# Attention stage of a hybrid layer: queries transposed once, the rows of the maxima transposed alone and placed by small DMAs

## The chip, the cores and the metric

One core of a Trainium2 chip runs the whole layer in one launch. The metric is device time in microseconds (us). The kernel before has a median of 642.3 us over three runs (640.35 to 645.07). The trace is of one profiled execution of it, which took 642.13 us.

## The reference

Four sequences of 256 tokens, 256 features each, go through four residual blocks: a state-space block, a mixture of experts, causal attention, and the same mixture of experts once more. Only attention bears on the change:

```python
q = (x @ wq.T).reshape(B, T, H, HD).transpose(0, 2, 1, 3)     # 32 heads of 8
k = (x @ wk.T).reshape(B, T, HKV, HD).transpose(0, 2, 1, 3)   # 8 key heads, each for 4 query heads
q = _apply_rope(q, cos, sin); k = _apply_rope(k, cos, sin)
scores = jnp.einsum('bhtd,bhsd->bhts', q, k) / math.sqrt(HD)
attn = jax.nn.softmax(scores + mask, axis=-1)                 # mask: causal
y = jnp.einsum('bhts,bhsd->bhtd', attn, v)
x = x + y.transpose(0, 2, 1, 3).reshape(B, T, D) @ wo.T
```

## The kernel before, in words

The stages follow one another with a barrier between them: state-space block, expert stage 1, `attention_stage` (from L569), expert stage 2. In attention each sequence `b` is cut into two tiles of 128 tokens (`t` or `tt` = 0, 1).

**Operands.** To keep float32 accuracy with bf16 matmuls, q and k are each split into three bf16 parts, and the products wanted are laid side by side along the contraction: a head has `ROWS` = 64 rows, of which `TYPES * HD` = 48 hold the parts. Three more rows (48 to 50) hold the negated row maximum of the query, again in three bf16 parts, against ones in the keys (L726), so that the score matmul gives "score minus maximum" at once. `qs` holds this with tokens on partitions. Two heads (128 rows) go through TensorE at a time (`pe.transpose`, L910), 16 pairs a tile.

**Twice through TensorE.** The maxima must be known before they can be put in. So the queries are transposed first with zeros in the three rows (pieces `qTa`: two a tile, eight transposes each, then one ScalarE copy of 128x1024 from PSUM into `qTa`, L855). With them the pieces `max0` (8 for tile 0) and `max1` (16 for tile 1) compute all scores with queries on partitions, and VectorE takes the maximum of each row (L774, L776). After the last of them VectorE splits the maxima into three parts and writes these into `qs` (L781 to L787). Then the same queries are transposed once more, now with the maxima (pieces `qTb`: two a tile, eight transposes and one copy each, into `qTb`, L855). The score blocks read `qTb` and `kz` (L935).

**Score blocks.** A sequence has `NU` = 24 blocks (8 for tile 0, 16 for tile 1), 96 in all: one or two matmuls (L935, L939), one exponential on ScalarE (L863), and every fourth block a group of value matmuls (L954). The first block of a tile waits for the tile's `qTb` (L932).

**Order.** Each engine runs a list written out by hand: slot `g` = -1, 0, 1, ... has score block `g`, and the pieces of the table `FRONT` (L657) that are due in it. These prepare sequence 0 (nearly all in slot -1) and, during the blocks of a sequence, the next one. TensorE does in a slot: the score block, the first piece, the value group, the other pieces, the tails (output transposes and the output projection). ScalarE: the exponential, then its copies of the slot. VectorE: its pieces, the normalisation, the tails. Each engine works strictly in that order, so what stands behind a wait waits too. Pieces go through a ring of four PSUM buffers (`FB`, L886). `qTb` of sequence 0 is in slot -1 for tile 0, with the first two `max1` pieces behind it, and in slot 7 for tile 1, whose first score block is in slot 8. For the later sequences it is five or more slots ahead of its first score block: slots 19 and 26 for sequence 1, with its blocks in 24 and 32; 34, 36 and 45, 46 for sequence 2, blocks in 48 and 56; 59, 61 and 68 (twice) for sequence 3, blocks in 72 and 80.

SyncE, which issues DMAs on its queue (SPq), has nothing to do in the attention stage.

Of the kernel before, what the change touches and what calls it, by code (L numbers as in the profile page):

```python
# [568 lines left out]
def attention_stage(nc, x, W, tag):  # L569


    with ExitStack() as ctx:
# [52 lines left out]
        rows_ready = sem("rows_ready")  # L625
        max_rows_ready = [sem(f"max_rows_ready{t}") for t in range(TS)]
        scores_ready = sem("scores_ready")
# [23 lines left out]
        def two_to_a_slot(first, count):  # L651
# [16 lines left out]
             [2, 3, 3, 4, 4, 5, 5, 6]),  # L668
            ("qTb", 0, "act", [-1, -1], [19, 19], [10, 12], [11, 13]),
            ("max1", 1, "dve", two_to_a_slot(-1, 16), two_to_a_slot(18, 16),  # L670
             [8, 9, 9, 10, 11, 11, 12, 13, 13, 14, 15, 15, 16, 16, 16, 17],
             [7, 8, 8, 9, 10, 10, 11, 12, 12, 13, 14, 14, 15, 16, 16, 17]),
            ("qTb", 1, "act", [7, 7], [26, 26], [21, 22], [20, 20]),
        ]
# [32 lines left out]
        def _(dve):  # L707
# [23 lines left out]
            def front(n):  # L731
# [6 lines left out]
                if kind == "qkv":  # L738
# [28 lines left out]
                    dve.tensor_copy(qs[:, t, :, 5 * HD:6 * HD], parts[:, 2, 0:H * HD].rearrange("p (h d) -> p h d", d=HD)).then_inc(dve_done, own.step())  # L767
                    dve.memset(qs[:, t, :, TYPES * HD:TYPES * HD + 3], 0.0).then_inc(dve_done, own.step())
                    kp = parts[:, :, H * HD:QK].rearrange("p r (h d) -> p h r d", d=HD)
# [7 lines left out]
                if (kind == "max0" and m == G * REP // 2 - 1) or (kind == "max1" and m == G * REP - 1):  # L777

                    at = TYPES * HD
                    dve.wait_ge(tk, no)  # L780
                    dve.tensor_scalar(qs[:, t, :, at], top[:, t, :], -1.0, None, ALU.mult).then_inc(dve_done, own.step())  # L781
                    dve.wait_ge(dve_done, own.n)
                    dve.scalar_tensor_tensor(rest[:, :], top[:, t, :], -1.0, qs[:, t, :, at], ALU.mult, ALU.subtract).then_inc(dve_done, own.step())
                    dve.wait_ge(dve_done, own.n)
                    dve.tensor_copy(qs[:, t, :, at + 1], rest[:, :]).then_inc(dve_done, own.step())
                    dve.wait_ge(dve_done, own.n)
                    dve.tensor_tensor(qs[:, t, :, at + 2], rest[:, :], qs[:, t, :, at + 1], ALU.subtract).then_inc(max_rows_ready[t], 1)  # L787

# [36 lines left out]
        def _(act):  # L825
            def copy_q1(n):

                kind, b, t = SEQ[n][:3]
                if kind == "qkv":
                    act.wait_ge(parts_ready, TS * b + t + 1)  # L830
                    if b >= 1:
                        act.wait_ge(front_in_psum, place("qTb", b - 1, t, 1) + 1)
                    q1 = parts[:, 0, 0:H * HD].rearrange("p (h d) -> p h d", d=HD).unsqueeze(2).broadcast_to([P, H, 3, HD])
                    act.activation(qs[:, t, :, 0:3 * HD].rearrange("p h (r d) -> p h r d", d=HD), q1, ACT.Copy).then_inc(q1_copied, 1)

            def front(n):
                kind, b, t, m, who, _ = SEQ[n]
                if who != "act":
                    return
                src = pf[n % FB]  # L840
                act.wait_ge(front_in_psum, n + 1)
                tk = take_no(n)[0]
                if kind in ("kT", "qTb") and b >= 2:

                    act.wait_ge(scores_ready, (b - 1) * NU)
                if kind == "xnT":
                    act.activation(xnT[:, :, t * P:(t + 1) * P], src[:, 0:KD * P].rearrange("p (k n) -> p k n", k=KD), ACT.Copy).then_inc(tk, 1)
                if kind == "kT":
                    act.wait_ge(blank, 1 + 2 * (b % 2))
                    kT = src[:, 0:G * P // 2].bitcast(BF16).rearrange("p (g n) -> p g n", g=G)  # L850
                    act.activation(kz[b % 2][0:ROWS, :, 0, t * P:(t + 1) * P], kT[0:ROWS], ACT.Copy).then_inc(kz_half, 1)
                    act.activation(kz[b % 2][ROWS:P, :, 1, t * P:(t + 1) * P], kT[ROWS:P], ACT.Copy).then_inc(tk, 1)
                if kind in ("qTa", "qTb"):
                    dst = qTa if kind == "qTa" else qTb[b % 2][:, :, :, :].rearrange("p g i n -> p (g i) n")
                    act.activation(dst[:, 8 * m:8 * m + 8, t * P:(t + 1) * P], src[:, :].bitcast(BF16).rearrange("p (g n) -> p g n", g=8), ACT.Copy).then_inc(tk, 1)  # L855

# [22 lines left out]
        def _(pe):  # L879
            ident = C["ident"]  # L880

            def front(n):
# [12 lines left out]
                if kind == "kT":  # L895
# [3 lines left out]
                    for g in range(G):  # L899
                        mm = pe.transpose(out[:, g * P:(g + 1) * P], ks[:, t, 2 * g:2 * g + 2, :].rearrange("p h r -> p (h r)"), identb[:, :])  # L900
                if kind in ("qTa", "qTb"):
                    if kind == "qTa":
                        pe.wait_ge(rows_ready, TS * b + t + 1)
                        pe.wait_ge(q1_copied, TS * b + t + 1)
                    else:
                        pe.wait_ge(max_rows_ready[t], b + 1)
                    out = dst[:, :].bitcast(BF16)
                    for g in range(8):
                        w = 8 * m + g
                        mm = pe.transpose(out[:, g * P:(g + 1) * P], qs[:, t, 2 * w:2 * w + 2, :].rearrange("p h r -> p (h r)"), identb[:, :])  # L910
                if kind == "max0":
# [3 lines left out]
                    for w in range(2):  # L915
                        pair = 2 * m + w
                        out = dst[:, w * 256:(w + 1) * 256]
                        pe.matmul(out, qTa[:, pair, 0:P], kz[b % 2][:, pair // REP, :, 0:P], start=True, stop=False)
                        mm = pe.matmul(out, identb[:, :], hide[:, :, :], start=False, stop=True)  # L919
                if kind == "max1":  # L920
                    if m == 0:
                        pe.wait_ge(*take_no(place("qTa", b, 1, 1)))
                    pe.matmul(dst[:, :], qTa[:, m, P:2 * P], kz[b % 2][:, m // REP, :, :], start=True, stop=False)
                    mm = pe.matmul(dst[:, :].rearrange("p (h s) -> p h s", h=2)[:, :, P:2 * P], identb[:, :], hide[:, :, :], start=False, stop=True)  # L924
                mm.then_inc(front_in_psum, 1)

            def scores(g):
                b = g // NU
                tt, kv, sbk = BLOCKS[g % NU]
                if (kv, sbk) == (0, 0):  # L930

                    pe.wait_ge(*take_no(place("qTb", b, tt, 1)))  # L932
                if g >= SB:
                    pe.wait_ge(probs_ready, g - SB + 1)
                mm = pe.matmul(sT[g % SB][:, :], kz[b % 2][:, kv // 2, kv % 2, sbk * P:(sbk + 1) * P],  # L935
                               qTb[b % 2][:, kv // 2, :, tt * P:(tt + 1) * P], start=True, stop=(sbk < tt))
                if sbk == tt:
# [910 lines left out]
```

## Time and profile before

| what | value |
|---|---|
| median of three runs | 642.3 us |
| the profiled execution | 642.13 us, of which the span is 640.3 us |
| TensorE matmul busy (PE) | 533.3 us, 83% of the span |
| VectorE busy (DVE) | 313.1 us, 49% |
| ScalarE busy (ACT) | 274.2 us, 43% |
| attention stage | about 312 to 508.7 us from the span's start |

In all views times are microseconds from the start of the span. PE is TensorE's matmul side, PEld its weight loads, SPq SyncE's queue. A matmul's duration is from its start to its modelled end; matmuls overlap, so the pace of a group is its whole length divided by its number. The bracket at the end of a timeline row is the idle time of the engine before the row and what ended it. In the rows of stretches each engine has its busy time with the number of instructions, then TensorE's granted clock (1.00 is 2.4 GHz, 0.50 is 1.2 GHz), DMA share and GB/s.

### The profile page before, as it was taken

To read this page: it belongs to the slowest core of one execution; us is meant where nothing else is said; L and a number is where in the kernel's file an instruction comes from. 1 tells how busy PE (TensorE), PEld (TensorE's weight loads), DVE (VectorE), ACT (ScalarE), POOL (GpSimd) and SP (SyncE) were. 2 spreads that over 40 slices of the span, in tenths; PEclk is the share of its full clock that TensorE was granted. 3 is DMA by queue.
4 is the path that set the end of the run, shared out by engine and by line. 5 is a ranking of instruction groups with operands and counts; after the bars stand their busy time and mean duration, and the time that the engine had idled before them with its cause. 6 is when DMAs were issued, how large, how long until landed. Compare 5 with 4: busy or idle time off the path is not lost. (4 is left out here: it accounts for less than half of the span.)

```text
span 640.3 us, 10391 instructions
## 1 busy us (share of the span) xinstructions
PE 533.3 (83%) x3928; PEld 303.6 (47%) x3936; DVE 313.1 (49%) x791; ACT 274.2 (43%) x470; POOL 155.3 (24%) x152
## 2 busy tenths in 40 slices
PE   4987799989679999996267797997988599999992
PEld 3754455554335565643134454544532246566551
DVE  3555486856436122222668777867743335122222
ACT  1865254533223283211044665765675242571120
POOL 6561547467212340003400000000000105230004
PEclk9999699999879999999569998998999999999997
DMA  6007710000076222101000000000000001331004
GB/s 221 1 24 249 305 25 13 25 8 25 6 325 263 99 91 75 42 17 54 28 2 1 1 1 1 1 2 0 1 1 2 2 1 57 92 100 45 29 26 131
DMA packets 23845, 38.30 MB, mean 60 GB/s; under 512 B 4464, under 2 KB 20592, under 8 KB 23408
## 3 DMA queue, kind: packets, MB, share of 16 engines
q1 hardware_dynamic: 22256, 33.38, 14.8%
q0 software_dynamic: 1536, 4.20, 2.1%
q8 instruction: 35, 0.57, 0.4%
q14 instruction: 18, 0.15, 0.1%
HBM read 25.63 MB, written 9.83 MB: 55 GB/s over the span
## 5 line engine op out<-in xcount | busy, mean ns | idle before, releaser
L863 ACT ACTIVATE att_probs<-att_sT 128x512 f32<-128x512 f32 x96 | 56.2, 598 | 34.9 <-PE att_sT L939 28.3
L453 PE MATMUL ffn_pd<-down_sb,ffn_hT 128*128 128x256 f32 x256 | 61.3, 382 | 2.8 <-ACT ffn_hT L398 2.7
L438 PE MATMUL ffn_gu<-gate_up_sb,ffn_xgT 128*128 128x512 f32 x128 | 58.4, 599 | 0.0
L438 PE MATMUL ffn_gu<-gate_up_sb,ffn_xnT 128*128 128x512 f32 x128 | 58.0, 596 | 0.0
L393 ACT ACTIVATE ffn_sg<-ffn_gu 128x512 f32<-128x512 f32 x36 | 21.7, 603 | 73.4 <-PE ffn_gu L438 61.4
L453 PEld LDWEIGHTS ffn_pd<-down_sb,ffn_hT 128*128 128x128 f32 x256 | 46.4, 190 | 13.9 <-issue 5.3
L250 DVE COPY ffn_xgT<-ffn_px 128x256 f32<-128x256 f32 x20 | 8.5, 425 | 77.4 <-PE ffn_px L527 77.4
L398 ACT ACTIVATE ffn_hT<-ffn_pt 128x512 f32<-128x512 f32 x36 | 21.5, 597 | 57.5 <-PE ffn_pt L550 57.5
L256 DVE TENSOR_TENSOR ffn_h<-ffn_sg,ffn_gu 128x512 f32<-128x512 f32 x36 | 24.7, 685 | 43.8 <-ACT ffn_sg L393 43.7
L776 DVE TENSOR_REDUCE att_top<-att_pf 128x2 f32<-128x512 f32 x64 | 40.5, 684 | 7.3 <-PE att_pf L924 6.9
L224 POOL DMA_INDIRECT ffn_yback<-slots_y,ffn_slot x16 | 15.8, 986 | 109.5 <-DMA slots_y<-ffn_yout 105.2
L935 PE MATMUL att_sT<-att_qTb,att_kz 128*128 128x512 bf16 x96 | 36.6, 386 | 5.5 <-ACT att_probs L863 3.0
L1599 PE MATMUL ssd_pseg<-ssd_spread,for_ssd_sb 128*128 128x512 f32 x64 | 34.6, 628 | 1.7 <-POOL ssd_spread L1221 1.7
L1221 POOL TENSOR_TENSOR ssd_spread<-ssd_dAq,for_ssd_sb 128x512 f32<-128x512 f32 x32 | 33.3, 1048 | 8.7 <-PE ssd_pseg L1599 8.5
L438 PEld LDWEIGHTS ffn_gu<-gate_up_sb,ffn_xnT 128*128 128x128 f32 x128 | 23.1, 190 | 24.7 <-issue 24.7
L438 PEld LDWEIGHTS ffn_gu<-gate_up_sb,ffn_xgT 128*128 128x128 f32 x128 | 23.0, 190 | 23.3 <-issue 23.0
L212 POOL DMA_INDIRECT slots_x<-ffn_xscaled,ffn_slot x16 | 18.6, 1162 | 50.5 <-DVE ffn_xscaled L332 46.2
L699 POOL TENSOR_TENSOR att_rstd<-att_vareps,common_sb 128x2 f32<-128x2 f32 x4 | 2.8, 701 | 115.3 <-DVE att_vareps L711 115.3
L1300 DVE SCALAR_TENSOR_TENSOR ssd_conv<-ssd_pf,for_ssd_sb,ssd_conv 128x255 f32<-128x255 f32 (+2 forms) x60 | 26.1, 477 | 8.6 <-ACT ssd_conv L1442 7.8
L1483 ACT ACTIVATE ssd_pseg<-ssd_pseg 128x512 f32<-128x512 f32 x32 | 18.8, 586 | 26.2 <-PE ssd_pseg L1599 26.2
L1370 DVE TENSOR_TENSOR ssd_mixes<-ssd_pseg,ssd_cbm 128x512 f32<-128x512 f32 x32 | 21.9, 686 | 15.0 <-ACT ssd_pseg L1483 14.9
L774 DVE TENSOR_REDUCE att_top<-att_pf 128x4 f32<-128x512 f32 x32 | 20.9, 687 | 13.6 <-PE att_pf L919 13.3
(287 smaller groups left out, 1051.2 us busy)
## 6 DMA issues: line engine op xcount, KB each, us to landing
gate_up_sb<-gate_up SPq DMA_DIRECT2D x1, 6144.0 KB, 22.1
down_sb<-down SPq DMA_DIRECT2D x1, 4096.0 KB, 21.0
gate_up_sb<-gate_up SPq DMA_DIRECT2D x1, 3072.0 KB, 11.7
ffn_xg<-slots_x SPq DMA_DIRECT2D x20, 128.0 KB, 2.1
slots_y<-ffn_yout SPq DMA_DIRECT2D x20, 128.0 KB, 1.7
slots_x<-zeros SPq DMA_DIRECT2D x1, 2176.0 KB, 8.8
gate_up_sb<-ssd_xdt SPq DMA_DIRECT2D x128, 16.0 KB, 1.8
ffn_rest_x<-slots_x SPq DMA_DIRECT2D x14, 128.0 KB, 2.4
```

Source lines behind the costliest of these rows:

```text
L256: dve.tensor_tensor(h[u][:, :], sg[u][:, :], gu[u][:, FI:], ALU.mult).then_inc(h_ready, 1)
L393: act.activation(sg[u][:, :], gu[u][:, 0:FI], ACT.Silu).then_inc(silu_ready, 1)
L398: act.activation(hT[(u + 1) % 2][:, :, :], pt[:, :].rearrange("p (k n) -> p k n", k=KF), ACT.Copy).then_inc(hT_ready, 1)
L438: mm = pe.matmul(gu[u][:, cols], lhsT(k), W["gate_up"][:, e, k, cols], start=(k == 0), stop=(k == KD - 1))
L453: mm = pe.matmul(pd[:, 0:D], hT[u][:, k, :], W["down"][:, e, k, :], start=(k == 0), stop=(k == KF - 1))
L776: dve.tensor_reduce(top[:, 1, 2 * m:2 * m + 2], src[:, :].rearrange("p (h s) -> p h s", h=2), AX.X, ALU.max).then_inc(tk, 1)
L863: act.activation(probs[g % PB][:, :], sT[g % SB][:, :], ACT.Exp).then_inc(probs_ready, 1)
L935: mm = pe.matmul(sT[g % SB][:, :], kz[b % 2][:, kv // 2, kv % 2, sbk * P:(sbk + 1) * P], qTb[b % 2][:, kv // 2, :, tt * P:(tt + 1) * P], s ...
L1221: pool.tensor_tensor(spread[c % 3][:, :, :], dAq[:, c % CPT, c // CPT, :].unsqueeze(2).broadcast_to([P, HG, Q]), C["tri"].unsqueeze(1).bro ...
L1300: ins = dve.scalar_tensor_tensor(conv[:, m, k:], src[:, i * L:(i + 1) * L - k], C["conv_w"][:, m * TAPS + PAD - k:m * TAPS + PAD - k + 1], ...
L1370: dve.tensor_tensor(mix[m % (2 * CPT)], pseg[m % 2][:, :].rearrange("p (h t) -> p h t", t=Q), cbm[m // NCH % 2][:, m % NCH, :].unsqueeze(1 ...
L1599: pe.matmul(pseg[m % 2][:, :], C["behind"], spread[m % 3][:, :, :].rearrange("p h t -> p (h t)"), start=True, stop=True).then_inc(seg_read ...
```

## The change

`qTa` and the two `qTb` become two buffers `qT`, by the sequence's parity. The pieces `qTa` fill them (still with zeros in the three rows, which are now cleared once, at L723, and no longer per tile), and both the maxima and the score blocks read them. The pieces `qTb` go. In their place stands one piece `rows` per tile: VectorE writes the three parts of the maxima into `max_parts` (128 tokens x 96), TensorE transposes that once, ScalarE copies 96x128 out of PSUM into `max_rows`, and SyncE issues six DMAs a tile. Each takes 16 of the 96 partitions, 256 bytes of each, and lays them into one partition of `qT`, in 16 pieces. The first score block of a tile waits until all six have landed.

```diff
-        qTa = sb("qTa", [P, G * REP, L], BF16)
-        qTb = [sb(f"qTb{i}", [P, G, REP, L], BF16) for i in range(2)]
+        qT = [sb(f"qT{i}", [P, G * REP, L], BF16) for i in range(2)]
+        max_parts = sb("max_parts", [P, 3, HALF, G * REP], BF16)
+        max_rows = sb("max_rows", [3 * H, TS, P], BF16)
...
-            ("qTb", 0, "act", [-1, -1], [19, 19], [10, 12], [11, 13]),
+            ("rows", 0, "act", [-1], [19], [11], [12]),
...
-            ("qTb", 1, "act", [7, 7], [26, 26], [21, 22], [20, 20]),
+            ("rows", 1, "act", [7], [26], [21], [20]),
...
+        @block.sync
+        def _(sp):
+            for b in range(B):
+                for t in range(TS):
+                    sp.wait_ge(*take_no(place("rows", b, t, 0)))
+                    for r in range(3 * HALF):
+                        row = ROWS * (r % HALF) + TYPES * HD + r // HALF
+                        sp.dma_start(qT[b % 2][row:row + 1, :, t * P:(t + 1) * P],
+                                     max_rows[G * REP * r:G * REP * (r + 1), t, :]).then_inc(max_rows_placed[t], 16)
...
-                    dve.memset(qs[:, t, :, TYPES * HD:TYPES * HD + 3], 0.0).then_inc(dve_done, own.step())
...
+                    if TS * b + t >= 1:
+                        dve.wait_ge(front_in_psum, place("rows", *divmod(TS * b + t - 1, TS), 0) + 1)
+                    mp = [max_parts[:, c, :, :].rearrange("p h w -> p w h") for c in range(3)]
...
-                    dve.tensor_tensor(qs[:, t, :, at + 2], rest[:, :], qs[:, t, :, at + 1], ALU.subtract).then_inc(max_rows_ready[t], 1)
+                    dve.tensor_tensor(mp[2], rests, mp[1], ALU.subtract).then_inc(max_parts_ready, 1)
...
-                        act.wait_ge(front_in_psum, place("qTb", b - 1, t, 1) + 1)
+                        act.wait_ge(front_in_psum, place("qTa", b - 1, t, 1) + 1)
...
-                if kind in ("kT", "qTb") and b >= 2:
+                if kind in ("kT", "qTa") and b >= 2:
                     act.wait_ge(scores_ready, (b - 1) * NU)
...
+                if kind == "rows":
+                    if b >= 1:
+                        act.wait_ge(max_rows_placed[t], 16 * 3 * HALF * b)
+                    act.activation(max_rows[:, t, :], src[0:3 * H, 0:P // 2].bitcast(BF16), ACT.Copy).then_inc(tk, 1)
...
+                if kind == "rows":
+                    pe.wait_ge(max_parts_ready, TS * b + t + 1)
+                    mm = pe.transpose(dst[0:3 * H, 0:P // 2].bitcast(BF16), max_parts[:, :, :, :].rearrange("p c h w -> p (c h w)"), identb[:, :])
...
-                    pe.wait_ge(*take_no(place("qTb", b, tt, 1)))
+                    pe.wait_ge(max_rows_placed[tt], 16 * 3 * HALF * (b + 1))
...
-                               qTb[b % 2][:, kv // 2, :, tt * P:(tt + 1) * P], start=True, stop=(sbk < tt))
+                               qT[b % 2][:, REP * (kv // 2):REP * (kv // 2) + REP, tt * P:(tt + 1) * P], start=True, stop=(sbk < tt))
```

## Rows read from the trace of the kernel before

**Rows 1.** The page's 40 slices of the span, TensorE's busy tenths.

```profile
PE   4987799989679999996267797997988599999992
```

**Rows 2.** The chain that ended last, in order of time: its first engine work.

```profile
508.77 0.18 DVE ffn_vareps L230
```

**Rows 3.** Stretches of the attention stage (columns as said above).

```profile
343.30:376.00 32.70, 28.02 (x203) 15.56 (x204) 24.55 (x65) 22.53 (x36) 0.69 (x1) 1.00 0.01 1
...
394.20:398.20 4.00, 3.57 (x27) 2.63 (x28) 2.57 (x9) 2.24 (x4) 0.00 (x0) 0.57 0.00 0
...
442.30:446.40 4.10, 4.10 (x20) 2.95 (x18) 2.33 (x5) 0.95 (x2) 0.00 (x0) 0.58 0.00 0
446.40:472.40 26.00, 24.82 (x188) 12.75 (x189) 18.11 (x39) 17.27 (x27) 0.00 (x0) 1.00 0.00 1
```

**Rows 4.** Transposes, copies (ns min/median/max), one pair of qTb pieces, one fill.

```profile
L910 PE MATMUL att_pf<-att_identb,att_qs x256: 216/219/314, 325.3 to 472.4; 128*128 128x128 bf16 x128
...
L855 ACT ACTIVATE att_qTb<-att_pf x16: 1018/1018/1058, 341.4 to 472.6; 128x1024 bf16<-128x1024 bf16 x16
...
L851 ACT ACTIVATE att_kz<-att_pf x8: 573/588/590, 329.0 to 450.1; 64x512 bf16<-64x512 bf16 x8
...
378.05 1.05 PE L910 MATMUL att_pf<-att_identb,att_qs 128*128 128x128 bf16 x16
...
359.04 0.14 DVE L768 MEMSET att_qs<- 128x96 bf16 x1
```

**Rows 5.** Timeline, sequence 0, tile 0: last maxima, qTb, first score block.

```profile
340.28 0.30 DVE L787 TENSOR_TENSOR att_qs<-att_rest,att_qs 128x32 bf16<-128x32 f32 x1
340.73 1.05 PE L910 MATMUL att_pf<-att_identb,att_qs 128*128 128x128 bf16 x16 [2.49 <-DVE att_qs L787]
343.37 0.39 PE L935 MATMUL att_sT<-att_qTb,att_kz 128*128 128x512 bf16 x1 [0.93 <-ACT att_qTb L855]
344.97 7.30 DVE L776 TENSOR_REDUCE att_top<-att_pf 128x2 f32<-128x512 f32 x12
```

**Rows 6.** Timeline, sequence 0, tile 1: the same three steps.

```profile
355.06 0.30 DVE L787 TENSOR_TENSOR att_qs<-att_rest,att_qs 128x32 bf16<-128x32 f32 x1
355.51 1.05 PE L910 MATMUL att_pf<-att_identb,att_qs 128*128 128x128 bf16 x16 [0.56 <-DVE att_qs L787]
358.14 0.39 PE L935 MATMUL att_sT<-att_qTb,att_kz 128*128 128x512 bf16 x1 [1.58 <-ACT att_qTb L855]
```

**Rows 7.** SyncE's DMAs elsewhere: SBUF to SBUF (L1190), and one weight load.

```profile
L1190 SPq DMA_DIRECT2D gate_up_sb<-ssd_xdt x128: 507/591/1883, 32.1 to 162.5; - x128
...
DMA to landing us min/median/max: 1.7/1.8/3.7
...
32.09 18.45 SPq L1190 DMA_DIRECT2D gate_up_sb<-ssd_xdt  x28
...
180.18 0.43 SPq L1766 DMA_DIRECT2D qkv_sb<-qkv  x1
180.66 0.46 SPq L1767 DMA_DIRECT2D wo_sb<-wo  x1
```

**Rows 8.** Timeline of TensorE: first work after two long idle stretches.

```profile
393.66 0.39 PE L923 MATMUL att_pf<-att_kz,att_qTa 128*128 128x512 bf16 x1 [1.75 <-DVE att_top L776]
442.07 0.27 PE L918 MATMUL att_pf<-att_kz,att_qTa 128*128 128x256 bf16 x1 [2.07 <-ACT att_qTa L855]
```

**Rows 9.** Timeline around the qTb pieces of sequences 1 to 3.

```profile
382.29 2.04 DVE L776 TENSOR_REDUCE att_top<-att_pf 128x2 f32<-128x512 f32 x3 [0.73 <-PE att_pf L924]
...
396.69 1.66 PE L910 MATMUL att_pf<-att_identb,att_qs 128*128 128x128 bf16 x16 [0.37 <-DVE att_qs L787]
...
433.43 0.49 DVE L744 TENSOR_TENSOR att_ropeA<-att_pf,for_att_sb 128x320 f32<-128x320 f32 x1 [3.10 <-PE att_pf L894]
...
472.64 1.02 ACT L855 ACTIVATE att_qTb<-att_pf 128x1024 bf16<-128x1024 bf16 x1 [0.53 <-PE att_pf L910]
...
474.21 0.39 PE L935 MATMUL att_sT<-att_qTb,att_kz 128*128 128x512 bf16 x1 [0.74 <-ACT att_probs L863]
```

More of the change, by code:

```diff
@@ L625, in attention_stage @@
         rows_ready = sem("rows_ready")
-        max_rows_ready = [sem(f"max_rows_ready{t}") for t in range(TS)]
+        max_parts_ready = sem("max_parts_ready")
+        max_rows_placed = [sem(f"max_rows_placed{t}") for t in range(TS)]
         scores_ready = sem("scores_ready")
@@ L777, in front @@
                 if (kind == "max0" and m == G * REP // 2 - 1) or (kind == "max1" and m == G * REP - 1):
-                    at = TYPES * HD
                     dve.wait_ge(tk, no)
-                    dve.tensor_scalar(qs[:, t, :, at], top[:, t, :], -1.0, None, ALU.mult).then_inc(dve_done, own.step())
+                    if TS * b + t >= 1:
+                        dve.wait_ge(front_in_psum, place("rows", *divmod(TS * b + t - 1, TS), 0) + 1)
+                    mp = [max_parts[:, c, :, :].rearrange("p h w -> p w h") for c in range(3)]
+                    tops = top[:, t, :].rearrange("p (w h) -> p w h", h=HALF)
+                    rests = rest[:, :].rearrange("p (w h) -> p w h", h=HALF)
+                    dve.tensor_scalar(mp[0], tops, -1.0, None, ALU.mult).then_inc(dve_done, own.step())
                     dve.wait_ge(dve_done, own.n)
-                    dve.scalar_tensor_tensor(rest[:, :], top[:, t, :], -1.0, qs[:, t, :, at], ALU.mult, ALU.subtract).then_inc(dve_done, own.step())
+                    dve.scalar_tensor_tensor(rests, tops, -1.0, mp[0], ALU.mult, ALU.subtract).then_inc(dve_done, own.step())
                     dve.wait_ge(dve_done, own.n)
-                    dve.tensor_copy(qs[:, t, :, at + 1], rest[:, :]).then_inc(dve_done, own.step())
+                    dve.tensor_copy(mp[1], rests).then_inc(dve_done, own.step())
                     dve.wait_ge(dve_done, own.n)
-                    dve.tensor_tensor(qs[:, t, :, at + 2], rest[:, :], qs[:, t, :, at + 1], ALU.subtract).then_inc(max_rows_ready[t], 1)
+                    dve.tensor_tensor(mp[2], rests, mp[1], ALU.subtract).then_inc(max_parts_ready, 1)
             def tail(g):
@@ L852, in front @@
                     act.activation(kz[b % 2][ROWS:P, :, 1, t * P:(t + 1) * P], kT[ROWS:P], ACT.Copy).then_inc(tk, 1)
-                if kind in ("qTa", "qTb"):
-                    dst = qTa if kind == "qTa" else qTb[b % 2][:, :, :, :].rearrange("p g i n -> p (g i) n")
-                    act.activation(dst[:, 8 * m:8 * m + 8, t * P:(t + 1) * P], src[:, :].bitcast(BF16).rearrange("p (g n) -> p g n", g=8), ACT.Copy).then_inc(tk, 1)
+                if kind == "qTa":
+                    act.activation(qT[b % 2][:, 8 * m:8 * m + 8, t * P:(t + 1) * P], src[:, :].bitcast(BF16).rearrange("p (g n) -> p g n", g=8),
+                                   ACT.Copy).then_inc(tk, 1)
+                if kind == "rows":
+                    if b >= 1:
+                        act.wait_ge(max_rows_placed[t], 16 * 3 * HALF * b)
+                    act.activation(max_rows[:, t, :], src[0:3 * H, 0:P // 2].bitcast(BF16), ACT.Copy).then_inc(tk, 1)
             for g in SLOTS:
@@ L900, in front @@
                         mm = pe.transpose(out[:, g * P:(g + 1) * P], ks[:, t, 2 * g:2 * g + 2, :].rearrange("p h r -> p (h r)"), identb[:, :])
[L901 to L906, printed above, removed]
+                if kind == "rows":
+                    pe.wait_ge(max_parts_ready, TS * b + t + 1)
+                    mm = pe.transpose(dst[0:3 * H, 0:P // 2].bitcast(BF16), max_parts[:, :, :, :].rearrange("p c h w -> p (c h w)"), identb[:, :])
+                if kind == "qTa":
+                    pe.wait_ge(rows_ready, TS * b + t + 1)
+                    pe.wait_ge(q1_copied, TS * b + t + 1)
                     out = dst[:, :].bitcast(BF16)
@@ L917, in front @@
                         out = dst[:, w * 256:(w + 1) * 256]
-                        pe.matmul(out, qTa[:, pair, 0:P], kz[b % 2][:, pair // REP, :, 0:P], start=True, stop=False)
+                        pe.matmul(out, qT[b % 2][:, pair, 0:P], kz[b % 2][:, pair // REP, :, 0:P], start=True, stop=False)
                         mm = pe.matmul(out, identb[:, :], hide[:, :, :], start=False, stop=True)
@@ L922, in front @@
                         pe.wait_ge(*take_no(place("qTa", b, 1, 1)))
[L923 removed]
+                    pe.matmul(dst[:, :], qT[b % 2][:, m, P:2 * P], kz[b % 2][:, m // REP, :, :], start=True, stop=False)
                     mm = pe.matmul(dst[:, :].rearrange("p (h s) -> p h s", h=2)[:, :, P:2 * P], identb[:, :], hide[:, :, :], start=False, stop=True)
```

## The prediction

> **What bounds the kernel now.** I read the page first, then the chain of waits, then the attention stage by stretches, then the timelines around each piece that goes. The 40 slices show TensorE busy nearly everywhere, also in the slices of attention [rows 1]. The chain that ended last begins with work at 508.77 us, the first step of the second expert stage [rows 2]: a barrier stands there, so whatever ends attention earlier or later moves all that follows by the same amount, and the expert stages don't change. Inside attention no single engine rules. In the first 33 us of score blocks TensorE is busy 28.0, VectorE 24.6, ScalarE 22.5; late in the stage (446.4 to 472.4) TensorE is busy 24.8 of 26 [rows 3]. So time taken off TensorE counts in most places, time taken off ScalarE only where TensorE waits for it, and a new wait in TensorE's order counts in full, since everything on TensorE stands behind it.
>
> **What goes.** Half of the 256 transposes at L910 are `qTb`, and 16 copies of 1.02 us [rows 4]. Sixteen transposes take 1.05 us from first start to last end; as each ends 0.22 after its start, the pace is (1.05 - 0.22) / 15 = 0.055 us, and a tile's sixteen hold TensorE for about 0.9 us. Over eight tiles that is 7.1 us of TensorE and 16 x 1.02 = 16.3 us of ScalarE. VectorE loses eight fills of 0.14 us [rows 4]; they lie in a row of short copies, and I count them as nothing (at most 1.1 us).
>
> **What comes.** One transpose a tile (0.06 us of TensorE, 0.22 to its end), and one ScalarE copy of 128 columns. From 512 columns in 0.59 us and 1024 in 1.02 [rows 4] a column costs 0.85 ns and the rest 0.15 us, so it takes about 0.26 us. VectorE's four steps keep their sizes, with another stride; no row shows that stride, and as the sizes stay I see no gain in it; I bound it by nothing and by as much again (L787 takes 0.30 us [rows 5], so about 1 us a tile), and take nothing. VectorE's new wait is for the previous tile's transpose, many slots back, and should be over before it is reached. ScalarE's two changed waits (queries of the sequence two before read, previous rows placed) are for things long done as well.
>
> Then the DMAs: six a tile, 48 in all, on a queue that has nothing else in this stage. The nearest row is the SBUF-to-SBUF DMA of L1190. Twenty-eight in succession fill 18.45 us, so they follow one another at 0.66 us; each lands 1.8 us after its own issue starts [rows 7]. The issue itself takes that time (median 0.59): it is the queue's pace and not a wait for data. Weight loads follow at 0.48 us (180.18, 180.66). I take 0.64, near the L1190 rows, with 0.48 as the low end and 0.9 as the high one, for a longer issue among the six (the longest row is 1.88). So the sixth is issued 5 x 0.64 = 3.2 us after the first and lands at 3.2 + 1.8 = 5.0 us, from 4.2 to 6.3.
>
> The Trainium skill speaks to this in "DMA: Bandwidth & Descriptors", section "Issuing engines are not separate DMA queues": what it takes the sequencer to initiate a DMA is usually small beside the DMA itself. Here the row has 0.6 against 1.8 us for one DMA, and 3.2 against 1.8 for six, so the rows of this trace disagree; by the rule the six would land little more than 1.8 us after the first issue, which is the first rival below.
>
> **Where those 5 us show.** For sequences 1 to 3 the `rows` pieces stand four to thirteen slots ahead of their first score block. The tightest is sequence 1, tile 0, slot 19 against 24: the eight blocks of sequence 0's tile 0 take 343.37 to 358.14 [rows 5, 6], 1.85 us each, so five slots are about 9 us. Five microseconds are hidden there. For sequence 0 nothing hides them.
>
> *Tile 0.* The maxima are ready at 340.58, and the transpose starts at 340.73 [rows 5]. Now: transposed at 340.95, copied at about 341.3, sixth DMA landed at 346.3. The score block, which started at 343.37 [rows 5], starts 2.9 us later. Behind it in TensorE's order stand the `max1` pieces from the third on, and VectorE, which reduces them without a break from 344.97 [rows 5], gets them later by the same; the two pieces ahead of the wait run 0.9 us earlier, which gains nothing.
>
> *Tile 1.* Maxima at 355.36, transpose at 355.51 [rows 6]; landed at 355.73 + 0.3 + 5.0 = 361.05, against 358.14 for the block now: 2.9 us again. Behind it stand the next sequence's projection, value group and transposes, on which VectorE and ScalarE wait.
>
> *The clock.* TensorE would stand idle for 4.5 and 5.3 us. In this stage the granted clock fell to 0.57 and 0.58 (mostly the lower level of 1.2 GHz) for about 4 us each [rows 3], right behind idle stretches of 1.75 and 2.07 us [rows 8], though not behind the 2.49 us before 340.73 [rows 5]. I expect a fall behind each new wait. A stretch of 4 us at 0.57 does 4 x 0.43 = 1.7 us of work less; part of it falls where VectorE is the slower one anyway, so I take 1.3 at each place, between nothing and 2.
>
> Loss: 2 x 2.9 + 2 x 1.3 = 8.4 us, between 2 x 2.1 = 4.2 (0.48 pace, no fall of the clock) and 2 x (4.2 + 2) = 12.4.
>
> **What is regained in sequences 1 to 3**, tile by tile, by what stands behind the pieces [rows 9]. Sequence 1, tile 0: VectorE waits 0.73 for TensorE at 382.29, so 0.73 of the 0.9. Tile 1: at 396.69 the sixteen take 1.66 at the low clock; what follows moves up by some 1.4 there, worth 0.7 at full speed. Sequence 2: of each tile's two pieces the first stands where TensorE next waits for VectorE anyway, the second counts, 0.45 each (at 433.43 VectorE waits 3.10 us for TensorE); the same in sequence 3, tile 0: 3 x 0.45 = 1.35. Sequence 3, tile 1: ScalarE copies at 472.64 stand between two exponentials, and TensorE waits for the exponential at 474.21; without copies and transposes that block could start at about 472.65, so 1.5. Sum: 0.73 + 0.7 + 1.35 + 1.5 = 4.3 us, between 2 (only the waits seen) and 7 (six tiles at 0.9 in full, and 1.5).
>
> **Sum.** 642.13 (span 640.3, and 1.8 around it) + 8.4 - 4.3 = 646.2, so 646 us. The profiled execution lies 0.2 us under the median of the runs, so the same number stands against both.
>
> **Rivals.**
>
> *The six DMAs overlap, and the wait is no longer than now.* It holds if 16 short descriptors are issued much faster than the 0.66 us of the row: the break-even with today's two waits is a sixth landing 2.1 us after the first issue, a pace of 0.06. For it: the transfers are a quarter of L1190's bytes. Against: weight loads of many times the bytes have 0.48, so the pace doesn't follow size. Then only the gain is left: 642.13 - 4.3 = 637.8, and with the high gain of 7 us 635.1.
>
> *Nothing is regained and the clock makes it worse.* TensorE's transposes were covered everywhere by VectorE's chain (it waits in both directions all through the stage), and the two new idle stretches each bring a full slow one, 2.9 + 1.7 each: 642.13 + 9.2 = 651.3. It decides against my forecast from the point where less than about 2 us is regained. For it: VectorE is nearly as busy as TensorE at the start of the stage [rows 3]. Against: 433.43, 382.29 and 474.21, where others wait for TensorE or for the copies [rows 9].
>
> *ScalarE was the real bound.* It gets 16.3 - 8 x 0.26 = 14.2 us back. If its order set the pace, between 7 and 14 us would come back; at 10 the time is 642.1 + 8.4 - 10 = 640.5. Against it: TensorE is busy 24.8 of 26 us late in the stage [rows 3].
>
> **How the numbers follow.** Forecast, 641 to 649 around 646: 0.58. DMAs overlap (637.8): 0.13. Nothing regained (651): 0.2. ScalarE (640.5): 0.09. The range is 638.5 to 651: low end where the first rival starts to hold, high end short of the worst sum, 642.1 + 12.4 - 2 = 652.5. About 1% (6.4 us) is what a measurement of this kernel can tell from no change; faster than 635.7 needs the first rival with the high gain: 0.05. Slower than 648.6 is most of the second rival, and the forecast with long issues: 0.25. Within: 0.70.
>
> **What would show it.** In the changed profile: SPq with six issues a tile, 0.5 to 0.65 us apart, landing 1.8 us after; score block 0 about 5 us behind the small copy, and score block 8 as well, TensorE idle before each, named as waiting for a DMA; a granted clock under 1 right behind. In sequences 1 to 3 no TensorE wait for these DMAs, and attention from the end of sequence 0's blocks shorter by about 4 us. I am wrong if TensorE waits under 3 us at those two blocks, if a later block waits for rows, or if sequences 1 to 3 give back nothing or more than 7 us.

## The result, and the profile after

The kernel after takes 647.66 us (median of eight runs, 645.58 to 650.38) beside 641.14 us for the kernel before in the same series (eight runs, 637.95 to 645.07). The ratio is 1.0103, 95% interval 1.0071 to 1.0134, so it is 6.5 us slower; the forecast was 646.0, range 638.5 to 651.0. The runs of one kernel scatter by 2 to 8 us and a trace shows one of them, after's the longest of eight (650.38 us, span 648.6), e1's the longest of eleven (642.11), e5's, e8's and e9's the second shortest of twelve (637.12, 640.04, 635.70), so trace and median are both given.

From the page of the kernel after, the busy times and TensorE's 40 slices:

```profile
PE 534.6 (82%) x3816; PEld 300.5 (46%) x3816; DVE 313.2 (48%) x783; ACT 261.5 (40%) x462; POOL 155.1 (24%) x152
...
PE   4986999987689999993467497997998599999992
```

ScalarE has 12.7 us less work (274.2 before). TensorE has 128 transposes less and 8 more, and yet 1.3 us more busy time (533.3 before): part of its work ran at a lower clock. Its slice from 357 to 373 us fell from 7 to 4 tenths [rows 1]. The chain that ended last starts its engine work at the same place as before [rows 2], 7.39 us later:

```profile
516.16 0.18 DVE ffn_vareps L230
```

The timeline of the kernel after, first at tile 0 of sequence 0, answering to [rows 5], then at tile 1, answering to [rows 6]:

```profile
339.03 0.30 DVE L804 TENSOR_TENSOR att_max_parts<-att_rest,att_max_parts 128x32 bf16<-128x32 f32 x1
339.48 0.23 PE L924 MATMUL att_pf<-att_identb,att_max_parts 128*96 128x128 bf16 x1 [2.63 <-DVE att_max_parts L804]
...
339.75 0.27 ACT L876 ACTIVATE att_max_rows<-att_pf 96x128 bf16<-96x128 bf16 x1 [5.63 <-PE att_pf L924]
...
340.05 3.95 SPq L705 DMA_DIRECT2D att_qT<-att_max_rows  x6
...
345.24 0.61 PE L956 MATMUL att_sT<-att_qT,att_kz 128*128 128x512 bf16 x1 [4.82 <-DMA att_qT<-att_max_rows]
...
346.95 0.69 DVE L788 TENSOR_REDUCE att_top<-att_pf 128x2 f32<-128x512 f32 x1 [3.91 <-PE att_pf L945]
...
358.38 0.31 DVE L804 TENSOR_TENSOR att_max_parts<-att_rest,att_max_parts 128x32 bf16<-128x32 f32 x1
...
358.83 0.23 PE L924 MATMUL att_pf<-att_identb,att_max_parts 128*96 128x128 bf16 x1 [0.54 <-DVE att_max_parts L804]
...
359.39 4.29 SPq L705 DMA_DIRECT2D att_qT<-att_max_rows  x6
...
364.91 0.61 PE L956 MATMUL att_sT<-att_qT,att_kz 128*128 128x512 bf16 x1 [5.85 <-DMA att_qT<-att_max_rows]
```

The steps are to be followed as a chain: maxima ready at 339.33, transposed, copied in 0.27, six issues in 3.95 and 4.29 us, and the first score block 5.19 and 5.52 us after the first issue. TensorE stands idle for 4.82 and 5.85 us, named as waiting for the DMA, and VectorE, which needs the `max1` pieces behind that wait, for 3.91. The first score block itself takes 0.61 us instead of 0.39 [rows 5]: it already runs at the lower clock.

The line of the DMAs (durations in ns, least, median, most), answering to [rows 7]:

```profile
L705 SPq DMA_DIRECT2D att_qT<-att_max_rows x48: 502/589/1594, 340.0 to 482.1; - x48
...
DMA to landing us min/median/max: 1.7/1.8/2.8
```

In the view of waits (line, releaser, idle time, how many, the longest) only two of the eight tiles wait for these DMAs, both in sequence 0:

```profile
PE att_sT L956 <- DMA att_qT<-att_max_rows: 10.7, 2, 5.9
```

Stretches of the kernel after, answering to [rows 3] (the granted clock is the third column from the end):

```profile
341.60:348.40 6.80, 3.16 (x9) 1.34 (x10) 2.07 (x4) 0.60 (x1) 0.67 (x1) 0.51 0.02 4
348.40:362.00 13.60, 10.12 (x58) 5.08 (x55) 12.09 (x28) 5.78 (x12) 0.00 (x0) 1.00 0.01 2
362.10:368.90 6.80, 3.99 (x13) 1.57 (x13) 1.35 (x8) 1.26 (x2) 0.00 (x0) 0.51 0.01 2
...
403.00:409.80 6.80, 5.96 (x29) 3.93 (x27) 2.18 (x8) 4.31 (x7) 0.00 (x0) 0.51 0.03 5
...
512.30:522.50 10.20, 5.99 (x21) 4.23 (x22) 4.82 (x17) 1.90 (x4) 1.64 (x1) 0.50 0.00 2
```

The first and third are the expected falls to 1.2 GHz around the two waits. The fourth is the fall of before at 394.20 [rows 3], grown from about 4 to nearly 7 us. The last begins in the last steps of attention, where before had the full clock:

```profile
500.00:510.00 10.00, 4.38 (x23) 1.56 (x20) 2.66 (x8) 2.28 (x4) 0.94 (x1) 1.00 0.01 2
```

To see where the time went, the attention stage is cut at the first score blocks of the tiles. Each length below is the difference of two starts in the timeline (the first score block of a tile is a row of L935 or L956; "max" is the end of L787 or L804 at tile 0 of sequence 0, 340.58 in before and 339.33 in after; "end" is the `ffn_vareps` row). The experiments that follow are in the same table; all are lengths in us of one profiled execution each.

| kernel | max to 0 | 0 to 8 | 8 to 24 | 24 to 32 | 32 to 48 | 48 to 56 | 56 to 72 | 72 to end | sum |
|---|---|---|---|---|---|---|---|---|---|
| before | 2.78 | 14.78 | 30.45 | 22.24 | 22.39 | 20.66 | 20.90 | 33.98 | 168.2 |
| after | 5.90 | 19.67 | 31.75 | 23.37 | 21.45 | 20.65 | 19.11 | 34.92 | 176.8 |
| e1 | 2.78 | 14.78 | 29.81 | 23.44 | 21.44 | 20.63 | 19.11 | 34.92 | 166.9 |
| e2 | 5.85 | 19.98 | 32.32 | 22.11 | 22.38 | 20.67 | 20.89 | 33.98 | 178.2 |
| e3 | 6.77 | 17.43 | 29.79 | 20.94 | 21.45 | 20.63 | 19.12 | 34.92 | 171.1 |
| e4 | 4.56 | 18.08 | 31.44 | 23.27 | 21.45 | 20.63 | 19.12 | 34.93 | 173.5 |
| e5 | 8.77 | 10.28 | 30.10 | 21.46 | 21.46 | 18.96 | 19.12 | 33.99 | 164.1 |
| e6 | 9.22 | 10.92 | 31.97 | 21.63 | 22.40 | 20.67 | 20.90 | 33.99 | 171.7 |
| e7 | 9.22 | 10.92 | 31.31 | 21.47 | 21.45 | 18.96 | 19.13 | 33.99 | 166.5 |
| e8 | 3.99 | 16.94 | 31.25 | 21.40 | 21.44 | 18.95 | 19.11 | 33.98 | 167.1 |
| e9 | 3.99 | 13.20 | 30.88 | 20.94 | 21.44 | 20.63 | 19.11 | 33.98 | 164.2 |
| e10 | 3.77 | 15.14 | 31.95 | 22.31 | 22.38 | 20.66 | 20.90 | 33.98 | 171.1 |
| e11 | 2.78 | 14.77 | 29.80 | 20.94 | 21.44 | 21.21 | 19.11 | 33.98 | 164.0 |
| e12 | 4.12 | 12.79 | 30.85 | 20.96 | 21.44 | 21.21 | 19.12 | 33.98 | 164.5 |

Between before and after, sequence 0 (the first three columns) loses 3.12 + 4.89 + 1.30 = 9.3 us. Of the rest, two columns give 0.94 + 1.79 back, and two take 1.13 + 0.94. These last two were not foreseen.

What lies outside the table is not equal in the traces either: the maxima are ready at 338.74 us in e8 and at 336.90 in e9, which do the same work up to there, and at 341.19 in e11; from the `ffn_vareps` row to the end of the span it takes between 131.5 us (before) and 133.7 (e2). So the table accounts for attention, and whole kernels are compared by their medians.

### The profile page after: what moved, and what is told of

Read it like the earlier page. It is cut to its first block and busy times, and to the rows that moved or that the text cites. A ratio compares the mean times of both kernels' runs of the same rounds, so it can differ in the third digit from the quotient of the medians.

```text
span 648.6 us, 10196 instructions
## 1 busy us (share of the span) xinstructions
PE 534.6 (82%) x3816; PEld 300.5 (46%) x3816; DVE 313.2 (48%) x783; ACT 261.5 (40%) x462; POOL 155.1 (24%) x152
## 5 line engine op out<-in xcount | busy, mean ns | idle before, releaser
L956 PE MATMUL att_sT<-att_qT,att_kz 128*128 128x512 bf16 x96 | 37.4, 395 | 13.2 <-DMA att_qT<-att_max_rows 10.7
L786 DVE TENSOR_REDUCE att_top<-att_pf 128x4 f32<-128x512 f32 x32 | 20.9, 686 | 13.3 <-PE att_pf L940 12.9
```

## The experiments

**Loss and gain apart.** In e1 only sequence 0 keeps the second transposes, in e2 only sequences 1 to 3 do (`OLD` = [1, 2, 3]).

```diff
-            ("rows", 0, "act", [-1], [19], [11], [12]),
+            ("rows", 0, "act", *[[] if b in OLD else s for b, s in enumerate(([-1], [19], [11], [12]))]),
+            ("qTb", 0, "act", *[s if b in OLD else [] for b, s in enumerate(([-1, -1], [19, 19], [10, 12], [11, 13]))]),
...
+        OLD = [0]
+        NEW = [b for b in range(B) if b not in OLD]
```

> Sequence 0 is transposed a second time with its maxima as in the kernel before; sequences 1 to 3 keep the small DMAs. Theory: the loss sits at the two waits of sequence 0 alone and some 4 us are regained in sequences 1 to 3, so this is about 4 us under the kernel before (637) and 10 us under the changed kernel. Rival (nothing is regained, the transposes were covered): level with the kernel before, 641, within 1 us.

> The other half: only sequence 0 uses the small DMAs, sequences 1 to 3 are transposed twice as in the kernel before. Theory: the whole loss without the gain, about 10 us over the kernel before (651): 3.1 and 3.4 us at the two waits and 3 to 4 us from the clock behind them. Rival (nothing is regained): the same time as the changed kernel, 647.7.

e1: 640.46 us, ratio to before 0.9962 (0.9936 to 0.9987), a gain of 2.4 us, between the theory and its rival. e2: 653.37 us, 1.0163 (1.0136 to 1.0189), a loss of 10.5 us, close to the theory's 10 and far from the rival. So sequence 0 alone makes the kernel slower, and sequences 1 to 3 alone make it faster. 10.5 - 2.4 = 8.1 stands beside the 6.5 measured for both. Each half can also be had from after: by the ratios it lies 9.0 us over e1 (the loss) and 3.8 under e2 (the gain). So the loss is 9.0 to 10.5 us and the gain 2.4 to 3.8.

**The clock behind the waits.** e3 is the kernel after, with useless matmuls ahead of sequence 0's two waits.

```diff
+                    if b == 0:
+                        if tt == 1:
+                            pe.wait_ge(y_ready, 1)
+                        for _ in range((20, 25)[tt]):
+                            pe.matmul(ot[:, :], identb[:, :], kz[0][:, 0, :, :], start=True, stop=True)
                     pe.wait_ge(max_rows_placed[tt], 16 * 3 * HALF * (b + 1))
```

> The changed kernel, with 20 and 25 matmuls of 512 columns into an unused buffer on TensorE ahead of the two waits of sequence 0 (work added, results unused). Theory: TensorE doesn't idle, the granted clock stays at 1.00 behind both waits, and the 1.5 and 1.9 us that the low clock costs there come back: 644.3, some 3.4 us under the changed kernel, with score blocks 0 and 8 as late as in it. Rival (the clock costs nothing, as VectorE and ScalarE set the pace there): 647.7, no change.

645.36 us, 1.0059 (1.0039 to 1.0079): by the ratios 0.44% or 2.8 us under after; the theory had 3.4, the rival nothing. In its stretches the clock is full behind both waits (the 0.72 holds a fall that began ahead of the useless matmuls):

```profile
338.00:344.00 6.00, 4.37 (x15) 2.00 (x16) 3.49 (x10) 1.56 (x2) 0.69 (x1) 0.72 0.02 4
344.00:350.00 6.00, 6.00 (x33) 3.01 (x31) 2.79 (x5) 1.79 (x3) 0.00 (x0) 1.00 0.01 1
...
364.00:370.00 6.00, 4.28 (x38) 2.33 (x37) 3.96 (x14) 3.83 (x7) 0.00 (x0) 1.00 0.00 1
```

Score block 0 comes 0.87 us later than in after, since the twenty matmuls last longer than the DMAs, and still the kernel is faster. In its trace attention is 5.7 us shorter than in after's (176.8 and 171.1), but 2.4 of these lie from block 24 to 32, where nothing was put in.

**What in the DMAs costs.** In e4 ScalarE issues three of sequence 0's six. In e8 the six become two, each with 48 pieces of 256 bytes instead of 16.

```diff
+                    if b == 0:
+                        act.wait_ge(*take_no(n))
+                        for r in range(3, 3 * HALF):
...
+                            act.dma_start(qT[b % 2][row:row + 1, :, t * P:(t + 1) * P],
```

> The changed kernel, with three of sequence 0's six DMAs a tile issued by ScalarE, which waits there anyway, and three by SyncE. Theory: the price is the issue of six in succession at 0.6 us, so with three a queue the last lands some 1.9 us (tile 0) and 2.2 us (tile 1) sooner, and score blocks 0 and 8 start 3.2 us after the copy instead of 5.3 and 5.6: 4 us under the changed kernel (643.5), up to 7 under it if the clock then doesn't fall. Rival (issues of two queues go through one place and stand behind each other, or the landing is what takes the time): 647.7, no change.

```diff
-        max_parts = sb("max_parts", [P, 3, HALF, G * REP], BF16)
+        max_parts = sb("max_parts", [P, HALF, 3, G * REP], BF16)
...
+                    for r in range(HALF):
+                        row = ROWS * r + TYPES * HD
+                        sp.dma_start(qT[b % 2][row:row + 3, :, t * P:(t + 1) * P],
+                                     max_rows[3 * G * REP * r:3 * G * REP * (r + 1), t, :]).then_inc(max_rows_placed[t], 16)
```

> The kernel after, in its own order, with two DMAs a tile instead of six: the rows lie in max_rows by half first, and one DMA takes 48 of its partitions and lays them into three partitions of qT. The same bytes in the same 96 pieces of 256 bytes; only the number of issues differs (16 in the stage instead of 48). Theory (what costs is the issue of each DMA, about 0.62 us): each of the two issues still takes 0.5 to 0.6 us, the second lands about 2.5 us sooner than the sixth did, so score block 0 stands about 3.4 us behind the maxima (5.9 in after, 2.8 in before) and block 8 about 3.7 (6.2 in after); 5 us go, and some of the slow clock behind the waits: 640 to 642 us. Rival (the price goes by the pieces, 16 of them in 0.6 us): an issue of 48 pieces takes about 1.8 us, the waits stay at 5.5 to 6.2, and the time at 647 to 648.

e4: 647.40 us, 1.0088 (1.0064 to 1.0113), not to be told from after: the theory's 643.5 was wrong in the time, and the rival's 647.7 right. Yet the theory was right in the wait: from the maxima to block 0 it takes 4.56 us instead of 5.90, and at tile 1 4.00 instead of 6.22. Why the median does not show these 3.5 us stays open. Its timeline shows the other queue, and ScalarE held up by issuing, its table load behind that:

```profile
340.65 2.09 ACTq L881 DMA_DIRECT2D att_qT<-att_max_rows  x3
342.77 1.28 ACT L890 ACT_TABLE_LOAD   x1 [2.15 <-issue]
...
344.50 0.61 PE L962 MATMUL att_sT<-att_qT,att_kz 128*128 128x512 bf16 x1 [3.48 <-DMA att_qT<-att_max_rows]
```

and in its stretches the clock still falls behind both waits, the shorter ones too:

```profile
342.60:349.40 6.80, 4.90 (x15) 2.04 (x16) 3.12 (x6) 2.48 (x3) 0.27 (x1) 0.52 0.01 3
...
363.20:366.60 3.40, 3.40 (x12) 0.88 (x10) 0.94 (x3) 0.49 (x1) 0.00 (x0) 0.56 0.02 5
```

e8: 643.89 us, 1.0020 (0.9998 to 1.0043), 0.8% or 5.3 us under after (the theory had 640 to 642, the rival 647 to 648). Its DMA line and its two waits:

```profile
L705 SPq DMA_DIRECT2D att_qT<-att_max_rows x16: 697/698/885, 339.5 to 470.3; - x16
```

```profile
342.73 0.61 PE L956 MATMUL att_sT<-att_qT,att_kz 128*128 128x512 bf16 x1 [2.25 <-DMA att_qT<-att_max_rows]
...
359.66 0.61 PE L956 MATMUL att_sT<-att_qT,att_kz 128*128 128x512 bf16 x1 [3.35 <-DMA att_qT<-att_max_rows]
```

Three times the pieces take 0.70 us to issue instead of 0.59, so the price goes by the DMA and hardly by its pieces; the waits fall from 4.82 and 5.85 to 2.25 and 3.35. Both first blocks still take 0.61, so the lower clock is still there. By the traces e8's attention is as short as e1's (167.1 and 166.9 us), but one trace is of a short run of its kernel and the other of the longest; by the medians e8 lies 0.6% higher, and what makes most of its runs longer is not shown.

**Covering the waits.** e5 puts all sixteen `max1` pieces of sequence 0 ahead of block 0, so that VectorE's reduces fill the wait, and the `rows` piece of tile 1 in slot 2. e6 is the same order in the kernel before, e7 in e1.

```diff
-            ("max1", 1, "dve", two_to_a_slot(-1, 16), two_to_a_slot(18, 16),
+            ("max1", 1, "dve", [-1] * 16, two_to_a_slot(18, 16),
...
-            ("rows", 1, "act", [7], [26], [21], [20]),
+            ("rows", 1, "act", [2], [26], [21], [20]),
```

> The kernel after, with all sixteen max1 pieces of sequence 0 put ahead of its score block 0 (slot -1, before only two stood there), and the rows piece of its tile 1 in slot 2 instead of slot 7. The same work on every engine, the same 48 DMAs; only the order changes, so that both DMA waits of sequence 0 lie beside VectorE's reduces of max1. Theory (the loss is the two uncovered DMA waits and the slow clock behind them): from the maxima of tile 0 to score block 0 it takes longer, but the eight blocks after it lose their reduces, and the wait ahead of block 8 (6.2 us in after) goes; about 638 us, 3 to 4 under before and 9 under after. Rival (the waits are hidden anyway, or the DMAs cost through something else than the wait): within 2 us of after, 646 to 648.

> The kernel before with the same reorder alone: all sixteen max1 pieces of sequence 0 in slot -1, the second transposes (qTb) of its tile 1 in slot 2. No DMA anywhere. It prices the reorder by itself. Theory: in the kernel before there is no long wait to cover, only about 1.5 to 2.5 us at the two qTb copies of sequence 0, so 639 to 642 us, at most 2.5 under before; then what the reorder gives to after (about 9) is the DMA waits' price. Rival (the reorder is simply a better order): it gives before as much as it gives after, 633 to 635 us.

> Sequence 0 transposed twice as before, sequences 1 to 3 by the small DMAs (as in e1), and the reorder of sequence 0's max1 pieces on top. If the gain of e1 (2.4 us under before) and that of the reorder alone (e6) add up: e6 less 2.4, about 637 to 639 us, and about as fast as e5 if covered DMA waits cost nothing. If the transposes regained in sequences 1 to 3 were only hidden behind a late start, it equals e6.

e5: 639.97 us, 0.9974 (0.9948 to 1.0001): 1.3% or 8.3 us under after, close to the theory's 9; under before it is 1.7 us and not 3 to 4, and the interval still holds no difference. e6: 646.16, 1.0061 (1.0036 to 1.0086): outside both guesses, the order alone costs the kernel before 3.9 us. e7: 643.88, 1.0022 (0.9995 to 1.0049), 0.39% or 2.5 us under e6; e1 lies 2.4 under before, so the two edits add up within intervals of 0.3% each, though the number was missed with that of e6. e5 and e7 differ only in sequence 0: in this order the small DMAs come out 0.48% or 3.1 us under the second transposes there, the two intervals just touching. The same order thus costs 3.9 us where nothing waits for DMAs and gives 8.3 where something does. The timeline of e5 has both halves of that: the reduces run through where TensorE waited, and at block 8 one microsecond of the wait is left:

```profile
339.60 9.84 DVE L788 TENSOR_REDUCE att_top<-att_pf 128x2 f32<-128x512 f32 x16 [0.93 <-PE att_pf L945]
...
357.73 0.39 PE L956 MATMUL att_sT<-att_qT,att_kz 128*128 128x512 bf16 x1 [1.00 <-DMA att_qT<-att_max_rows]
```

In e6 the sixteen pieces, at the pace of their 9.66 us of reduces, stand between the maxima and block 0, whereas in before all but the first two lay beside the eight blocks [rows 5]: 9.22 + 10.92 against 2.78 + 14.78 is 2.6 us more, and another 1.5 are lost from block 8 to 24.

```profile
340.53 9.66 DVE L776 TENSOR_REDUCE att_top<-att_pf 128x2 f32<-128x512 f32 x16 [1.56 <-PE att_pf L924]
...
348.19 0.38 PE L935 MATMUL att_sT<-att_qTb,att_kz 128*128 128x512 bf16 x1
```

**A version that beats both.** e9 joins the two DMAs of e8 with a milder order; e10 is that order in the kernel before.

```diff
-            ("max1", 1, "dve", two_to_a_slot(-1, 16), two_to_a_slot(18, 16),
+            ("max1", 1, "dve", [-1] * 6 + two_to_a_slot(0, 10), two_to_a_slot(18, 16),
...
-            ("rows", 1, "act", [7], [26], [21], [20]),
+            ("rows", 1, "act", [5], [26], [21], [20]),
```

> e8 with a milder reorder of sequence 0 than e5: six of the sixteen max1 pieces ahead of score block 0 (two in after, sixteen in e5), the other ten two a slot in slots 0 to 4, and the rows piece of tile 1 in slot 5 instead of 7. VectorE's ten microseconds of reduces then start at the maxima of tile 0 and run without a break, and the shorter DMA waits lie beside them. Theory: the second maxima are ready at about 350.6 on the scale of e5 (355.4 in before), block 8 starts about 3 to 4 us sooner than in before, and the gain of sequences 1 to 3 (2.4 by e1) stays: 634 to 637 us, the fastest. Rival (ScalarE's and TensorE's eight blocks need that time anyway, or the clock takes it back): no better than e5, 640.

> The kernel before with the same milder reorder alone (six max1 pieces ahead of block 0, ten in slots 0 to 4, the second transposes of tile 1 in slot 5). It tells how much of e9 is the order. Theory: the copies of the second transposes (two of 1.02 us on ScalarE, and the sixteen transposes) stand ahead of block 0 as before, so the order gives 1 to 3 us: 638 to 641. Rival, from e6 (the full reorder cost before 4 us): 643 to 646.

e9: 638.58 us, 0.9950 (0.9919 to 0.9980), 3.2 us under before and 1.5% under after; the median lies between the theory's 634 to 637 and the rival's 640. e10: 644.83, 1.0034 (1.0013 to 1.0056): the rival was right, the order costs before 2.2 us. e9 cannot be told from e1 (0.9962), which keeps the second transposes in sequence 0 and the old order: what is shown is that both beat before. In e9's timeline six reduces run beside the DMAs, ten beside the blocks, and block 8 waits 0.21 us:

```profile
337.80 3.89 DVE L788 TENSOR_REDUCE att_top<-att_pf 128x2 f32<-128x512 f32 x6 [0.90 <-PE att_pf L945]
...
340.90 0.39 PE L956 MATMUL att_sT<-att_qT,att_kz 128*128 128x512 bf16 x1
...
354.10 0.39 PE L956 MATMUL att_sT<-att_qT,att_kz 128*128 128x512 bf16 x1 [0.21 <-DMA att_qT<-att_max_rows]
```

**The clock in sequences 1 to 3.** e11 is e1, and e12 is e9, with useless matmuls in two idle stretches.

```diff
+            FILL = {("max1", 1, 1, 15): (3, 8), ("max0", 3, 0, 0): (8, 9)}
...
+                if (kind, b, t, m) in FILL:
+                    done, count = FILL[kind, b, t, m]
+                    pe.wait_ge(y_ready, done)
+                    for _ in range(count):
+                        pe.matmul(ot[:, :], hide[:, 0, :], identb[:, :].unsqueeze(1).broadcast_to([P, REP, P]), start=True, stop=True)
```

> e1 (sequence 0 transposed twice, sequences 1 to 3 by DMAs) with useless matmuls of 512 columns in two places where TensorE stands idle in it: eight ahead of the last max1 piece of sequence 1 (1.70 us idle at 393.03 in e1) and nine ahead of the first max0 piece of sequence 3 (2.07 us idle at 441.71). They write a PSUM buffer that is free there and nobody reads them. Theory (the gain of sequences 1 to 3 is there, and a lower clock behind these idle stretches gives part of it back): the granted clock stays at 1 behind both places, the step from block 24 to 32 takes 21.4 us (23.4 in e1, 22.2 in before) and that from 48 to 56 takes 19.0 (20.6 in e1 and before), and the median falls from 640.5 to about 637, the lower group of e1's runs. Rival (the gain is smaller than reckoned and the clock has no part in it; the useless matmuls only stand in the way): 640 to 642.

> e9 (two DMAs a tile and the milder order) with the same useless matmuls in the same two places. e9's runs lie in two groups, six at 635.3 to 637.3 and six at 639.9 to 642.4, the second at a lower mean granted clock. Theory: the groups are a longer or shorter stretch at the low clock, so that the median falls from 638.6 to about 636, and fewer runs lie above 639. Rival: the two groups have their cause elsewhere, and the median stays at 638 to 640.

e11: 638.83 us, 0.9963 (0.9941 to 0.9984), beside e1's 0.9962: no difference over the runs. e12: 637.83, 0.9955 (0.9930 to 0.9980), beside e9's 0.9950: none either. Only the spread moved. Six of e1's eleven runs take 640.5 to 642.1 us at a mean granted clock of 0.939, the other five 635.8 to 637.5 at 0.941 to 0.946; e11's twelve take 635.3 to 640.0 at 0.944 to 0.951. Of e9's twelve six lie above 639, of e12's four. In the traces the first place did what the theory says. First e1 in one stretch, then e11 in the same:

```profile
394.20:401.00 6.80, 5.79 (x30) 4.05 (x29) 2.32 (x8) 4.45 (x7) 0.00 (x0) 0.53 0.03 5
```

```profile
394.20:401.00 6.80, 5.61 (x41) 3.78 (x41) 3.27 (x10) 4.97 (x8) 0.00 (x0) 1.00 0.03 5
```

With the clock full the step from block 24 to 32 takes 20.94 us instead of 23.44. The second place was badly chosen: the useless matmuls waited there for VectorE, and the step from 48 to 56 grew from 20.63 to 21.21 although the clock stayed full. Its timeline:

```profile
440.04 2.12 PE L931 MATMUL att_ot<-att_identb,att_hide 128*128 128x512 bf16 x9 [2.38 <-DVE att_y L834]
```

So one trace shows what the clock takes there, and the spread of e1 goes with the clock; that it decides the medians is not shown.

## Why the prediction was right, point by point

*The DMAs.* Predicted: one issue each 0.64 us, the sixth landed 5.0 us after the first issue. Measured: 5.19 and 5.52, since one issue of each six took longer (3.95 and 4.29 us for six). e8 shows that the issue is the price. The first rival, six DMAs that overlap, fell with that. With a second queue (e4) the waits shrink by 1.3 and 2.2 us of about 6. The Trainium skill ("DMA: Bandwidth & Descriptors", "Issuing engines are not separate DMA queues") says that issuing from several engines saves only the sequencer's time to initiate, usually small beside the DMA; the traces agree that this time can be saved, and disagree that it is small: 3.95 us of the 5.19.

*The waits.* Predicted 2.9 us more at each of the two tiles. In the table it is 5.90 - 2.78 = 3.1 and, at tile 1, 364.91 - 358.69 = 6.22 against 358.14 - 355.36 = 2.78 [rows 6], 3.4 more. No later tile waits, as predicted; the `rows` pieces stand five to thirteen slots ahead there, not four to thirteen.

*The clock.* Predicted 1.3 us at each place, between nothing and 2. e2 against before, where nothing else differs, gives 1.5 at tile 0 (19.98 less the 6.47 of tile 1's wait is 13.51, against 14.78 - 2.78 = 12.00) and 1.9 at tile 1 (32.32 - 30.45); that it is the clock is shown by e3, where with the full clock behind the waits the same lengths are 11.8 (17.43 less 5.61 of wait) and 29.79. Loss in all: predicted 8.4, by e2's trace 10.0, by the medians 9.0 to 10.5.

*The small prices.* The copy took 0.27 us (0.26 predicted), and VectorE's four steps 0.24, 0.19, 0.24 and 0.30 (before 0.24, 0.21, 0.24 and 0.30): the stride costs nothing.

*What is regained.* Predicted 4.3 us: 0.73 + 0.7 in sequence 1's two tiles, 0.9 in sequence 2, 0.45 + 1.5 in sequence 3. The places were right. Where the clock is equal, the table has 0.64 (8 to 24, e1), 0.7 (24 to 32, e11 against e6, both at the full clock), 0.95 (32 to 48) and 1.79 (56 to 72), together 4.1. What failed is that this was reckoned at an unchanged clock: in after and e1 the low stretch near block 24 became longer (23.4 instead of 20.9), and the last projection ran at the low clock (2.07 us instead of 1.13), which is the 0.94 in the last but one column. So by the medians 2.4 to 3.8 us are left, and in e1's trace, of its longest run, 1.3.

*The barrier.* Predicted: the expert stages don't change, and what attention gains moves all that follows. This holds only within about 2 us: in e1's trace attention ends 1.2 us sooner than in before, and the span is the same 640.3.

*The sum.* 8.4 - 4.3 = 4.1 us were predicted, and 6.5 measured: the loss came out 0.6 to 2.1 us larger and the gain 0.5 to 1.9 smaller, both in the same direction. That 646 is only 1.7 us low is in part luck: it started from 642.13, and the median of before in the later series is 641.14. At 1.03% it lies on the bound between "within 1%" and "slower". The rival in which nothing is regained (651) looks right in after's trace alone. It falls as "nothing" by e1, whose interval (0.8 to 4.1 us gained) excludes it but not a gain under its own mark of 2. ScalarE as the bound falls too: it lost 12.7 us of work (14.2 predicted), and e1 gained 2.4.

## What to carry to other kernels

A DMA between two places in SBUF has a price per issue, here 0.6 us each in succession and 1.8 to land: before work is handed to several small DMAs, count their issues, merge them (here two of 48 pieces instead of six of 16 gave 5.3 us), and ask at each use, the first of a stage above all, what stands in front of it. If nothing does, move work there whose time is needed anyway; the same move costs time where there is no wait to cover (e5 and e6: -8.3 and +3.9 us). A gain reckoned from removed TensorE work holds at an unchanged clock; where TensorE now waits for another engine, part of it can be lost again to a longer stretch at 1.2 GHz, as from block 24 to 32 in the traces of after and e1.

## What the runs showed of the hardware that was not expected

The granted clock follows from more than the idle time just before. At the same `max1` piece of sequence 1, behind 1.69 to 1.75 us of idle, before was at 0.57 for 4 us [rows 3, 8] and e1 at 0.53 for 6.8 (its stretch above), while e9 kept the full clock. So it is at the first `max0` piece of sequence 3, behind 2.07 us of idle in each of these traces: the clock falls in before [rows 3, 8], and stays full in e8, whose step from block 48 to 56 takes 18.95 us where before takes 20.66. What decides between them stays open. The piece and its idle time in the timeline of e9, and then the stretch around it:

```profile
390.00 0.39 PE L944 MATMUL att_pf<-att_kz,att_qT 128*128 128x512 bf16 x1 [1.69 <-DVE att_top L788]
```

```profile
388.00:400.00 12.00, 9.02 (x64) 5.16 (x63) 8.01 (x26) 7.66 (x13) 0.00 (x0) 1.00 0.02 3
```

The piece of sequence 3 in the timeline of e8:

```profile
442.56 0.27 PE L939 MATMUL att_pf<-att_kz,att_qT 128*128 128x256 bf16 x1 [2.07 <-ACT att_qT L871]
```

Issues are uneven: 0.5 to 0.6 us as a rule, and up to 1.59 in after (L705), as also at L1190 [rows 7].
